# Cross-attention scores laid out with keys on partitions in fp32, and GpSimd out of the self attention

## The edit

The scores are computed with keys on the output's partitions: a 128-key piece of the projected keys is the stationary operand and the queries of a head (64 x 128) are the moving one, in plain fp32, without the split in high and low parts of keys and queries. So the probabilities have the layout that the weighing needs, and no transpose of them is left. A maximum over keys is now one across partitions: VectorE takes an elementwise maximum over 16 key pieces, TensorE transposes what is left (`turn_top`), VectorE reduces it over the free dimension, TensorE spreads the result over all partitions in PSUM (`spread_top`), and VectorE subtracts it from the scores. ScalarE copies scores out and exponentiates units of 8 key pieces of both heads. VectorE sums the exponentials elementwise, and a matmul with ones sums over partitions. The weighing lags 8 steps behind, no longer 6. In self attention the normalization of probabilities, the head mask on values and a bias go from GpSimd to VectorE, the splits of activations become items of their own in the order, and the Newton steps of the inverse root use two operations per column in place of three.

```diff
-    LAG_EXP, LAG_TURN, LAG_WEIGH = 5, 6, 8
+    LAG_WEIGH, RING = 8, 4
...
-        self.LAST = self.TOTAL + 7
+        self.LAST = self.TOTAL + 9
...
-                for m, (l, a) in enumerate(((0, 0), (1, 0), (0, 1))):
+                for c in range(SB):
                     for h in range(2):
                         rows = slice(h * HD, (h + 1) * HD)
-                        mm = nc.tensor.matmul(ps[:, SCB + h], q[rows, i % 2, l], kst[rows, t % 2, a], start=m == 0, stop=m == 2)
-                        if m == 2:
+                        mm = nc.tensor.matmul(ps[:, SCB + h, c * P:(c + 1) * P], kst[rows, t % 2, c * P:(c + 1) * P], q[rows, i % 2],
+                                              start=True, stop=True)
+                        if c == SB - 1:
                             mm.then_inc(s_psum, 1)
 
-            def transpose_probs(w):
...
-                        mm = nc.tensor.transpose(ps[:, TB + half, m * P:(m + 1) * P], prob[:, i % 2, h, c * P:(c + 1) * P], ident[:])
-                    mm.then_inc(t_psum, 1)
+            def turn_top(i):
+                pe.wait_ge(mx_done, i + 1)
+                pe.wait_ge(sub_done, 2 * i)
+                for h in range(2):
+                    mm = nc.tensor.transpose(ps[:, MB, h * P:(h + 1) * P], mx[:, h, 0], ident[:])
+                mm.then_inc(turn_psum, 1)
+
+            def spread_top(i):
+                pe.wait_ge(m_done, i + 1)
+                for h in range(2):
+                    mm = nc.tensor.matmul(ps[:, MB, (2 + h) * P:(3 + h) * P], tops[:, i % 2, h:h + 1].broadcast_to([P, P]), ident[:],
+                                          start=True, stop=True)
+                mm.then_inc(spread_psum, 1)
...
-                            nc.tensor.matmul(ps[h * HD:(h + 1) * HD, OB, P:2 * P], rinv[:, i % 2, h:h + 1].broadcast_to([P, HD]),
-                                             ident[:], start=False, stop=True, skip_group_check=True)
+                            nc.tensor.matmul(ps[h * HD:(h + 1) * HD, OB, P:2 * P], ones[:], total[:, h],
+                                             start=False, stop=True, skip_group_check=True)
...
-                w = t - G.LAG_TURN
+                w, i = t - G.LAG_WEIGH, (t - SB) // SB
                 if t < TOTAL:
                     keys(t)
-                if 0 <= w < TOTAL:
-                    transpose_probs(w)
+                if t % SB == 1 and 0 <= i < NB * NP:
+                    turn_top(i)
+                if t % SB == 2 and 0 <= i < NB * NP:
+                    spread_top(i)
                 if 1 <= t <= TOTAL:
                     scores(t - 1)
...
+                    nc.scalar.activation(kst[:, t % 2], ps[:, G.bank["k", t]], ACT.Identity,
+                                         bias=bkT[:, i % NP:i % NP + 1]).then_inc(k_out, 1)
...
+                    nc.scalar.copy(prob[:, unit % UNITS, :, s * SB:(s + 1) * SB], ps[:, SCB:SCB + 2].rearrange("p h (c t) -> p h c t", c=SB)
+                                   ).then_inc(s_out, 1)
...
+                    p = prob[:, unit % UNITS]
+                    nc.scalar.activation(p, p, ACT.Exp, scale=SCALE).then_inc(exp_done, 1)
...
+            def max_step(i, s):
+                dve.wait_ge(s_out, SB * i + s + 1)
...
+                so_far = blocks(2 * i, 0) if s == 1 else mx[:]
+                nc.vector.tensor_tensor(mx[:], ps[:, SCB:SCB + 2].rearrange("p h (c t) -> p h c t", c=SB), so_far, ALU.max
+                                        ).then_inc(top_done, 1)
...
+            def below_max(i, a):
+                dve.wait_ge(spread_psum, i + 1)
+                p = prob[:, (2 * i + a) % UNITS]
+                top = ps[:, MB, 2 * P:].rearrange("p (h t) -> p h t", h=2)[:, :, None].broadcast_to([P, 2, UC, P])
+                nc.vector.tensor_tensor(p, p, top, ALU.subtract).then_inc(sub_done, 1)
+
+            def sum_step(i, s):
+                dve.wait_ge(exp_done, 2 * i + s // 2 + 1)
...
+                so_far = blocks(2 * i, 0) if s == 1 else sm[:]
+                nc.vector.tensor_tensor(sm[:], blocks(2 * i + s // 2, s % 2), so_far, ALU.add).then_inc(sum_done, 1)
...
         elif kind == "sr":
             u = G.unit[item[1:]]
             dve.wait_ge(self.out["sl"], u + 1)
-            if u >= 4:
-                dve.wait_ge(self.norm_done, u - 3)
             V.reciprocal(self.rinv[:, u % 4], self.sums[:, u % 4]).then_inc(self.rinv_done, 1)
+            dve.wait_ge(self.rinv_done, u + 1)
+            p = self.prob[u % 6]
+            V.tensor_tensor(p[:], p[:], self.rinv[:, u % 4, :, None].broadcast_to([P, R, P]), ALU.mult).then_inc(self.norm_done, 1)
```

More of the change, by code:

```diff
@@ L121, in __init__ @@
             for n in range(NC):
-                self.products[half * h + 5 + n // SB].append(("v", h, n))
+                self.products[half * h + 7 + n // SB].append(("v", h, n))
         self.outs = []
@@ L141, in __init__ @@
         ring = [x for x in self.first if x[0] == "v"]
-        banks, last = deque(range(3)), {}
+        banks, last = deque(range(self.RING)), {}
         self.bank, self.earlier, self.nth, self.unit, counts = {}, {}, {}, {}, {}
@@ L149, in place @@
                 place_one(y)
+        ends = {"sx": "xl", "sw": "al", "sh": "hl"}
         at = {x: n for n, x in enumerate(self.rest)}
+        at.update({x: at[ends[x[0]], x[1]] for x in self.rest if x[0] in ends})
         def place_one(x):
@@ L167, in __init__ @@
             if t == self.TOTAL:
-                for bank in (3, 4):
+                for bank in (4, 5):
                     banks.append(bank)
@@ L172, in __init__ @@
                 place(x)
-        banks.extend((5, 6, 7))
-        last.update({5: ("t", 0), 6: ("t", 1), 7: ("a",)})
+        banks.extend((6, 7))
+        last.update({6: ("m",), 7: ("a",)})
         for x in self.rest:
@@ L187, in __init__ @@
         work += [(half * h - 6 + c, ("wv", h, c)) for h in range(1, self.HALVES) for c in range(C)]
-        work += [(self.STEPS * b - 3 + n // 4 + n % 4 // 2, ("ctx", b, n)) for b in range(1, NB + 1) for n in range(NC)]
+        work += [(self.STEPS * b - (4 if b < NB else 3) + n // 2 - n // 6, ("ctx", b, n)) for b in range(1, NB + 1) for n in range(NC)]
         work.sort(key=lambda w: (w[0], ("ctx", "wk", "wv").index(w[1][0]), w[1]))
@@ L256, in __init__ @@
         self.hlo = at("hlo", [P, C, NB * P], wo_at, F32R)
[L257 to L265, removed]
+        self.qT, self.kT = at("qT", [P, 2, R, P], unit_at[0]), at("kT", [P, 2, R, P], unit_at[0] + 4 * KB)
+        self.qn, self.kn = at("qn", [P, D], unit_at[1]), at("kn", [P, D], unit_at[1] + 2 * KB)
+        self.v, self.vb = at("v", [P, 2, H, HD], unit_at[1] + 4 * KB), at("vb", [P, H, HD], kst_at)
+        self.prob = ([at(f"prob{n}", [P, R, P], unit_at[4] + 2 * n * KB) for n in range(4)]
+                     + [at("prob4", [P, R, P], kst_at + 2 * KB), at("prob5", [P, R, P], spare_at)])
+        self.pT = at("pT", [P, 2 * R, R, P], unit_at[2])
+        self.xn2 = at("xn2", [P, D], spare_at + 2 * KB)
+        self.ao = at("ao", [P, 2, C, P], spare_at + 4 * KB, F32R)
+        self.g = at("g", [P, 16, NB, E], attn_at)
         self.raw = at("raw", [P, 3, C, BANK], v_at)
@@ L284, in __init__ @@
         self.acc = [at("acc0", [P, NB, EG, P], M.wv_at), at("acc1", [P, NB, EG, P], M.wv_at + 8 * KB),
[L285 to L289, removed]
+                    at("acc2", [P, NB, EG, P], unit_at[2])]
+        self.qkv = at("qkv", [P, 3, NB, P], unit_at[0])
+        self.eprob, self.eprobT = at("eprob", [P, NB, P], unit_at[0] + 6 * KB), at("eprobT", [P, NB, P], unit_at[4])
+        self.eqT = at("eqT", [P, 2, NB * P], unit_at[1])
+        self.eao = at("eao", [P, 2, NB, P], unit_at[1] + 4 * KB, F32R)
         self.psum = {k: sem(k + "_psum") for k in self.KINDS}
@@ L356, in pool @@
         nc, G, kind = self.nc, self.G, item[0]
[L357 to L377, removed]
+        if kind == "const":
             pool.wait_ge(X.pv_done, 2 * G.TOTAL)
@@ L386, in pool @@
                                     pattern=[[-1, P]], channel_multiplier=1).then_inc(self.const_done, 1)
-        elif kind == "wt" and item[1] in self.BY_POOL:
+        elif kind == "wl" and item[1] in self.BY_POOL:
             m = item[1]
@@ L600, in root, with wide_root @@
     def root(self, dve, x, y, part):
-        V, E = self.nc.vector, x.shape[-1]
[L603 to L608, removed]
+        V, columns = self.nc.vector, [slice(n, n + 1) for n in range(x.shape[-1])]
+        bits, near, minus = self.bits, self.near, self.minus
+        if part == 0:
+            V.tensor_scalar(minus[:, :len(columns)], x, -0.5, None, ALU.mult)
+            self.step(dve, V.tensor_scalar(bits[:, :len(columns)], x.bitcast(I32), 1, None, ALU.logical_shift_right))
+            self.step(dve, V.tensor_scalar(y.bitcast(I32), bits[:, :len(columns)], -1, 0x5F3759DF, ALU.mult, ALU.add))
+        else:
+            for c in columns:
```

(173 more changed lines are left out.)

242 lines of the change are left out of this document (82 added, 160 removed).

## The program it belongs to

```python
# cross attention: 16 heads of 64, 128 queries against 2048 keys, for 4 batches
q = (layernorm(x) @ Wq + bq).reshape(4, 128, 16, 64)
k = (ctx @ Wk + bk).reshape(4, 2048, 16, 64)
v = (ctx @ Wv + bv).reshape(4, 2048, 16, 64)
logits = einsum('bshd,bShd->bhsS', q, k) / 8
attn = einsum('bhsS,bShd->bshd', softmax(logits, -1), v).reshape(4, 128, 1024)
x = x + attn @ Wo + bo
# self attention: 16 heads of 32, 128 tokens, head mask, 4 batches
x = x + self_attention(layernorm(x))
# experts: gating over 16 experts, causal attention of width 128, 4 batches
x = x + experts(layernorm(x))
```

## Baseline

| What | Value |
|---|---|
| Median of 3 runs | 1469.93 us |
| The profiled execution's own time | 1469.58 us |
| Span of the profiled execution | 1467.8 us |
| TensorE (PE) busy | 1417.4 us, 97% |
| TensorE weight loads (PEld), overlapped | 1119.6 us, 76% |
| VectorE (DVE) busy | 759.2 us, 52% |
| ScalarE (ACT) busy | 493.4 us, 34% |
| GpSimd (POOL) busy | 198.8 us, 14% |
| TensorE's share of the chain that ended last | 92% |
| Mean granted TensorE clock | 0.987 |

### One profiled run, no edit

One profiled execution on the slowest core, in us unless ns is written; L12 is line 12 of the kernel. 1 busy time (PEld: TensorE's weight loads), 2 busy tenths in 40 slices (PEclk: granted clock), 3 DMA queues, 4 the chain that ended last, 5 costly groups with the idle time before them and its releaser, 6 DMA issues.

```text
span 1467.8 us, 22757 instructions
## 1 busy us (share of the span) xinstructions
PE 1417.4 (97%) x8628; PEld 1119.6 (76%) x8628; DVE 759.2 (52%) x1784; ACT 493.4 (34%) x1113; POOL 198.8 (14%) x164
## 2 busy tenths in 40 slices
PE   6999999999999999999999999999999887799999
PEld 5877788778777877787777777877887666678877
DVE  6445533463355335533443464345435556877769
ACT  4235521561155116412531373135214624222210
POOL 2321100220020003100100140011000233300030
PEclk9999999999999999999999999999999998799999
DMA  6511100240020004201100150021001320113300
GB/s 215 187 40 34 30 12 0 78 128 12 1 80 12 12 11 137 69 0 46 35 23 1 54 145 19 1 61 30 11 1 44 112 88 30 58 58 117 101 13 29
DMA packets 45817, 78.33 MB, mean 53 GB/s; under 512 B 6688, under 2 KB 14912, under 8 KB 44688
## 3 DMA queue, kind: packets, MB, share of 16 engines
q1 hardware_dynamic: 44192, 72.38, 15.9%
q0 software_dynamic: 1520, 4.51, 0.9%
HBM read 71.63 MB, written 5.24 MB: 52 GB/s over the span
## 4 chain that ended last, share of the span: by engine, by line
PE 92%; DVE 4%; ACT 1%; issue 1%; DMA 1%; POOL 0%; SPq 0%; ACTq 0%; DVEq 0%
PE b_ps L1121 25%; PE b_ps L1099 25%; PE b_ps L479 9%; PE b_ps L1168 8%; PE b_ps L1137 8%; PE b_ps L1150 7%; PE b_ps L505 3%; PE b_ps L410 3%; PE b_ps L1109 2%; PE b_ps L1191 1%; PE b_ps L415 1%; DMA b_raw_v<-in_Wv 1%; ACT b_ctxT L1227 0%; PE b_ps L1161 0%; ACT t_prob L549 0%
## 5 line engine op out<-in xcount | busy, mean ns | idle before, releaser
L1121 PE MATMUL b_ps<-b_ctxT,wk 128*128 128x512 f32 x1536 | 390.0, 402 | 0.0
L1099 PE MATMUL b_ps<-wv,b_ctxT 128*128 128x512 f32 x1536 | 368.1, 398 | 12.0 <-DVE b_ctxT L1325 12.0
L1099 PEld LDWEIGHTS b_ps<-wv,b_ctxT 128*128 128x128 f32 x1536 | 288.1, 189 | 85.3 <-issue 19.9
L1121 PEld LDWEIGHTS b_ps<-b_ctxT,wk 128*128 128x128 f32 x1536 | 281.5, 188 | 86.8 <-issue 25.0
L1302 ACT COPY b_pT<-b_ps 128x512 f32<-128x512 f32 x128 | 74.9, 585 | 604.1 <-PE b_ps L1150 603.4
L1431 DVE COPY b_pT<-b_ps 128x512 f32<-128x512 f32 x128 | 88.3, 690 | 254.8 <-PE b_ps L1150 254.6
L1343 DVE COPY b_V<-b_ps 128x512 f32<-128x512 f32 x128 | 88.4, 691 | 239.6 <-PE b_ps L1099 239.6
L1293 ACT ACTIVATE b_prob<-b_prob,b_negm 128x512 f32<-128x512 f32 x256 | 183.0, 720 | 58.1 <-DVE b_negm L1452 58.1
L1446 DVE TENSOR_SCALAR_CACHE_REDUCE b_prob<-b_ps 128x512 f32<-128x512 f32 x256 | 166.5, 688 | 29.7 <-PE b_ps L1137 28.1
L1059 POOL TENSOR_TENSOR wk<-stage,wk 128x512 fp32r<-128x512 f32 x30 | 38.9, 1296 | 761.0 <-ACT wk L1235 761.0
L1150 PE MATMUL b_ps<-ident,b_prob 128*128 128x128 f32 x1024 | 133.0, 272 | 3.9 <-DVE b_pT L1431 3.6
(11 more groups left out here) (197 smaller groups left out, 1126.1 us busy)
## 6 DMA issues: line engine op xcount, KB each, us to landing
stage<-in_ctx SPq DMA_DIRECT2D x64, 256.0 KB, 2.9
b_wo<-in_Wo SPq DMA_DIRECT2D x8, 1024.0 KB, 6.4
stage<-in_Wk SPq DMA_DIRECT2D x30, 256.0 KB, 2.6
stage<-in_Wv SPq DMA_DIRECT2D x28, 256.0 KB, 3.2
b_q<-q_s SPq DMA_DIRECT2D x32, 128.0 KB, 3.1
stage<-in_self_w SPq DMA_DIRECT2D x16, 256.0 KB, 3.0
t_raw<-in_q_proj SPq DMA_DIRECT2D x16, 256.0 KB, 4.4
t_raw<-in_k_proj SPq DMA_DIRECT2D x16, 256.0 KB, 3.3
```

The costliest lines, as they stand in the source:

```text
L1099: mm = nc.tensor.matmul(ps[:, G.bank[item]], ctxT[:, a, k, n * P:(n + 1) * P], wv[:, w, k], start=m == 0, stop=m == len(terms) - 1)
L1121: mm = nc.tensor.matmul(ps[:, G.bank["k", t]], wk[:, i % 2, w, k], ctxT[:, a, k, s * BANK:(s + 1) * BANK], start=m == 0, stop=m == len(ter ...
```

## On the chip

Faster: a run takes 3.4% less time than it did.

The changed kernel takes 1419.59 us (median, 1419.36 to 1420.36) against 1469.53 us for the kernel before on the same chip: a ratio of 0.9662 with a 95% interval of 0.9645 to 0.9678. It is 50 us faster where 154 us were forecast, and the time lies 75 us above the end of the range.

The account below looks back on a forecast made before the run. TensorE was taken to bound the loop; 1.18 us saved per step made 151 us over 128 steps, so 1470 - 151 + 5 (drain) - 8 (self attention and gating) = 1316 us, range 1292 to 1345 us.

Parts of the forecast that it names:

- The bound: Loop: TensorE sets the time, busy 893.8 of 900 us, so matmul time removed is saved if VectorE keeps up.
- VectorE at 4.9 of 7.4 us per step: Loop: VectorE's new work, 4.2 us per step, plus the value copy fits within a step, so TensorE should rarely wait.
- the price of the score matmuls: Loop: eight fp32 score matmuls of 128 moving columns take 0.55 us per step, replacing six that take 0.89 us.
- Transposes gone: Loop: removing the eight transposes saves 0.96 us per step, from their start to that of the scores.
- Turns and spreads: Loop: two turns and two spreads per pair of heads, about 0.12 us each, add 0.12 us per step.
- Drain after the last keys: After the loop's last scores: the drain gets longer by some 5 us.
- Self attention and experts: Self attention and gating, where TensorE idles in part: normalization on VectorE and shorter roots give back about 8 us.
- The strongest rival of the forecast: Loop: maximum's chain exposed 7 us in each of 32 pairs, 224 us, giving about 1540 us; chance of slower 0.03.

Follow-up runs that it names:

- one-pass scores: The changed kernel with projected keys and queries rounded to fp32r, so each of the eight score matmuls is one reduced-precision product: 1374.81 us.

## Review

### Why the prediction missed by two thirds of the gain

The main cause of the 50 us: the transposes of probabilities left TensorE's path, worth 0.87 x 128 = 111 us. Of that the dearer scores took back 0.20 x 128 = 26 us, the turns and spreads 0.85 x 32 = 27 us, and the longer end of the cross attention some 10 us. Transposes added again to the changed kernel, eight per step, brought 103 us back.

**The bound was right.** TensorE sets the end of a step before and after: inside the loop it was idle for 6.2 of 900 us before and for 12.5 of 850 us after. The forecast had VectorE at 4.9 of 7.4 us per step, 66%; it was busy 62% of the loop, whose steps took 7.9 us. Leaving the whole maximum out, with 288 us of VectorE's work, saved 34 us, of which 30.3 us were TensorE's own work.

**The step that failed is the price of the score matmuls, 0.55 us per step.** The forecast divided the weighing's time by its records, the profile's entries for TensorE's instructions, "1.97/32 = 0.062 us each". Eight of those are 0.50 us, and it put the scores at 0.55 us. But the 32 records were 16 matmuls, since each fp32 matmul leaves two. Eight score matmuls are 16 records and take 1.09 us. So the scores did not give 0.34 us per step, they cost 0.20 us more than the split fp32r product before, 0.89 us. Plain fp32 scores alone, of the high parts only and in the old orientation of the kernel before, made that kernel 20 us slower; scores with operands rounded to fp32r, one record each, made the changed kernel 45 us faster. Counting the issued matmuls against the records in the rows would have shown it: 16 weighing matmuls in two steps stood as x32. The self-attention scores, 128 records for 64 matmuls, carried the same error, so the second row confirmed the first without being independent of it.

The Trainium skill, "FP8 and Floating Point Precision", section Matmul Precision (TensorE Precision Notes), states that true fp32 takes four passes through the array. The traces agree in direction: with 512 moving columns a plain fp32 score matmul took 1.05/2 = 0.525 us of the step and an fp32r one 0.89/6 = 0.148 us, a factor of 3.5; with 128 columns they took 1.09/8 = 0.136 and 0.59/8 = 0.074 us, a factor of 1.8.

The other terms were smaller. The forecast of 1316 us and the measured 1420 us differ by 104 us:

| Term | Forecast | Measured in the traces and runs | Adds |
|---|---|---|---|
| Scores, per step | 0.55 us | 1.09 us | 69 us |
| Transposes gone, per step | 0.96 us | 0.87 us | 12 us |
| Turns and spreads, per pair | 0.48 us | 0.31 + 0.54 = 0.85 us | 12 us |
| Drain after the last keys | +5 us | +9.7 us | 5 us |
| Self attention and experts | -8 us | -0.7 us | 7 us |
| Sum | | | 105 us |

**Turns and spreads** failed for the same reason: the spread is an fp32 matmul. Made a transpose, it took 0.32 us in place of 0.54 us for the two of a pair, and the kernel 1414.09 us.

**Transposes** were read from start to start, 0.96 us; 0.09 us of it is the switch from the whole array to its halves, and that stays. Put back into the changed kernel, they added 0.87 us of busy time per step.

**The drain** is longer since no key projections are left to cover the chain of the last pair. In the changed kernel TensorE waits there 5.42 us for the maximum, 2.83 us for its reduced rows and 3.92 us for the sums, and the granted clock falls to 0.52 between 1097 and 1107 us. With the maximum left out the same stretch took 44.8 us, against 43.4 us before and 53.1 us in the changed kernel, so 8.3 of the 9.7 us are the maximum's.

**The self attention** did not gain from leaving GpSimd. TensorE waited 13.6 us for normalized probabilities from GpSimd before and 14.7 us for them from VectorE after, where VectorE is busy for 98 of 126 us. Putting the normalization back on GpSimd left the time the same, 1418.48 against 1419.59 us. What the shorter roots gave by themselves was not run alone.

**The strongest rival of the forecast, an exposed chain of the maximum,** did not come about: in the loop the scores waited 6.4 us for it in all. It shows as soon as the scores get shorter: with one-pass scores these waits grew to 16.9 us.

### What to carry to other kernels

Before a row's mean becomes the price of an instruction, divide the records by what the program issues: here fp32 matmuls count double and transposes and fp32r products once, and that one factor made two thirds of the error. A split fp32r product of three terms is not dearer than one plain fp32 product when the moving operand is wide: 0.89 against 1.05 us with 512 columns. With 128 columns three terms would take about 3 x 0.59 = 1.8 us, an estimate from the one-term run, against 1.09 us for plain fp32. What pays in this change is the layout that needs no transposes, not the data type. Price a block on TensorE together with its neighbours, by taking it away or adding it, since the switch from the whole array to its halves, 0.09 us here, moves to the next block.

### What the runs showed of the hardware

A one-record fp32r product loses its advantage when the moving operand is narrow: on half arrays it took 0.89/6 = 0.148 us with 512 columns, and 0.59/8 = 0.074 us with 128 columns, half the time for a quarter of the columns (the 512 columns were keys, the 128 were queries). An fp32 record took 1.05/4 = 0.26 us with 512 columns and 1.09/16 = 0.068 us with 128, a quarter. So with 128 columns an fp32r record was no shorter than an fp32 record, and the fp32r scores were shorter because there were half as many records. What holds an fp32r record of 128 columns at 0.074 us no run tested.

TensorE's clock fell after short idle times at the end of the loop. In the changed kernel, after waits of 5.42 and 2.83 us, the 32 weighing records took 3.43 us, where they take 1.97 us at full clock, and the clock granted from 1097 to 1107 us was 0.52, near the lower of its two levels, 1.2 of 2.4 GHz:

```profile
1098.85 0.69 PE L1162 MATMUL b_ps<-ident,b_mx 128*128 128x128 f32 x2 [5.42 <-DVE b_mx L1431]
1102.37 1.23 PE L1168 MATMUL b_ps<-ident,b_tops 128*128 128x128 f32 x4 [2.83 <-DVE b_tops L1435]
1103.52 3.43 PE L1187 MATMUL b_ps<-b_prob,b_V 128*64 128x128 f32 x32
```
